# Converting two down chunks of every expert, and a new order of the expert units

### What is the reference?

```python
xn = _layernorm(x)
x = x + attention(xn, wq, wk, wv, tau, nu) + ffn(xn, gate_w, w_gate, w_up, w_down)
# ffn: 32 experts, the top 8 of them for each token
g = silu(einsum('th,ehi->eti', xt, w_gate))      # h 2048, i 768
u = einsum('th,ehi->eti', xt, w_up)
y = einsum('eti,eih->eth', g * u, w_down)
out = einsum('eth,te->th', y, full_w)
```

### What does the change do?

The 72 copies made during attention are no longer those of eight whole experts: they are chunks 7 and 8 of every expert, and chunk 6 of every fourth. The units of the experts stand in a new order. Before, the two halves of tile 0 and of the tiles 1 and 2 were spread among transposes and the units of the tiles 3 to 7; now nearly every unit of the tiles 0 to 2 has a unit of another kind or of a small tile beside it, the last two transposes swap their halves, and D units of the tiles 6 and 7 stand around the next expert's first G unit. So `h_sb` has two buffers. GpSimd's order of gathers, scatters and loads follows the new units; the down chunks of the next expert are issued after the last D unit, which now comes after that expert's first G unit.

```diff
-CV_STEP = 4
+CV_CHUNKS = [[(6, 4 * c)] + [(m, 4 * c + i) for i in range(4) for m in (7, 8)] for c in range(NCV)]
+CV_NO = {(ee, m): (c, k) for c, l in enumerate(CV_CHUNKS) for k, (m, ee) in enumerate(l)}
...
-        units += tr[0] + tr[1]
-        units += dn[0][:1] + tr[2] + dn[3] + dn[0][1:] + tr[3]
-        units += dn[1][:1] + tr[4] + dn[4] + dn[1][1:] + tr[5]
-        units += dn[5] + dn[2][:1] + tr[6] + dn[6] + tr[7] + dn[2][1:] + dn[7]
+        for kind, r, hf in DOWN_ORDER:
+            if kind == "D":
+                units.append(("D", ee, r, hf))
+            elif more:
+                units.append(("T", ee + 1, r, hf))
+        gu = [("G", ee + 1, ic, hf) for ic in range(NICC) for hf in range(2)] if more else []
+        units += [("D", ee, 6, 1), ("D", ee, 6, 0)] + gu[:1] + [("D", ee, 7, 0), ("D", ee, 7, 1)] + gu[1:]
     return units
...
+DOWN_ORDER = [(w[0], int(w[1]), "ab".index(w[2])) for w in (
+    "T0a T0b D0a T1b T1a D3b D0b T2a T2b D3a D1a T3b T3a D4b D1b T4a T4b D4a "
+    "D2a T5b T5a D5b D2b T6a T6b D5a T7b T7a").split()]
+POOL_ORDER = [(w[0], int(w[1])) for w in "R0 R1 S0 R2 S3 R3 S1 R4 S4 R5 S2 R6 S5 R7".split()]
...
-    h_sb = AT("h_sb", [128, NICC, NT, 128], BF16, offset=o + 136 * KB)
+    h_sb = [AT(f"h_sb{i}", [128, NICC, NT, 128], BF16, offset=o + (136, 182)[i] * KB) for i in range(2)]
...
+            load_gate_up(e, 1)
             for ee in range(NEXP):
-                if ee + 1 < NEXP:
-                    for m in range(NICC):
-                        e.wait_ge(S["unit_mm"], UNIT_NO[("G", ee, m, 1)] + 1)
-                        load_ring(e, ee + 1, m)
                 for what, r in POOL_ORDER:
...
                 if ee + 1 < NEXP:
-                    e.wait_ge(S["unit_mm"], UNIT_NO[("D", ee, D_ORDER[-1], 1)] + 1)
+                    e.wait_ge(S["unit_mm"], UNIT_NO[("D", ee, 7, 1)] + 1)
                     for m in range(NICC, RG):
                         load_ring(e, ee + 1, m)
+                scatter_y(e, ee, 6, bound_s)
+                scatter_y(e, ee, 7, bound_s)
+                if ee + 2 < NEXP:
+                    load_gate_up(e, ee + 2)
```

More of the change, by code:

```diff
@@ L113, in expert_units @@
 def expert_units():
-    units = []
-    for i in range(NT):
-        units += [("T", 0, i, 0), ("T", 0, i, 1)]
+    units = [("T", 0, i, hf) for i in range(NT) for hf in range(2)]
+    units += [("G", 0, ic, hf) for ic in range(NICC) for hf in range(2)]
     for ee in range(NEXP):
-        units += [("G", ee, ic, hf) for ic in range(NICC) for hf in range(2)]
         more = ee + 1 < NEXP
-        tr = [[("T", ee + 1, i, 0), ("T", ee + 1, i, 1)] if more else [] for i in range(NT)]
-        dn = [[("D", ee, i, 0), ("D", ee, i, 1)] for i in range(NT)]
-        units += tr[0] + tr[1]
-        units += dn[0][:1] + tr[2] + dn[3] + dn[0][1:] + tr[3]
-        units += dn[1][:1] + tr[4] + dn[4] + dn[1][1:] + tr[5]
-        units += dn[5] + dn[2][:1] + tr[6] + dn[6] + tr[7] + dn[2][1:] + dn[7]
-    return units
-D_ORDER = (3, 0, 4, 1, 5, 6, 2, 7)
-POOL_ORDER = (("R", 0), ("R", 1), ("R", 2), ("S", 3), ("S", 0), ("R", 3), ("R", 4), ("S", 4), ("S", 1), ("R", 5),
-              ("S", 5), ("R", 6), ("S", 6), ("R", 7), ("S", 2), ("S", 7))
+        for kind, r, hf in DOWN_ORDER:
[5 more added lines that the diff above has]
+        units += [("D", ee, 6, 1), ("D", ee, 6, 0)] + gu[:1] + [("D", ee, 7, 0), ("D", ee, 7, 1)] + gu[1:]
+    return units
+DOWN_ORDER = [(w[0], int(w[1]), "ab".index(w[2])) for w in (
+    "T0a T0b D0a T1b T1a D3b D0b T2a T2b D3a D1a T3b T3a D4b D1b T4a T4b D4a "
+    "D2a T5b T5a D5b D2b T6a T6b D5a T7b T7a").split()]
+POOL_ORDER = [(w[0], int(w[1])) for w in "R0 R1 S0 R2 S3 R3 S1 R4 S4 R5 S2 R6 S5 R7".split()]
 FIRST = first_schedule()
@@ L200, in build_nc @@
     vt_sb = A("vt_sb", [1, 16 * NEXP], I32)
-    sq_junk = [A(f"sq_junk{i}", [128, 512], BF16) for i in range(4)]
     auto_high = 229344 - nc.sbuf_bytes_remaining
-    B0 = 32 * KB
+    B0 = 28 * KB
     assert auto_high <= B0, f"autos too big: high water {auto_high}"
@@ L231, in build_nc @@
     ind_w = AT("ind_w", [128, 8 * NEXP, NT], BF16, offset=o + 124 * KB)
-    assert o3 + 29 * KB + 2560 <= 229344, o3
+    sq_junk = [AT(f"sq_junk{i}", [128, 512], BF16, offset=o3 + 29 * KB + 2560 + KB * i) for i in range(4)]
+    assert o3 + 33 * KB + 2560 <= 229344, o3
     ring = [AT(f"ring{i}", [128, 4096], BF16, offset=o + 8 * KB * i) for i in range(RG)]
@@ L282, in sync_program @@
                 e.wait_ge(S[f"rg_in{m}"], 16 * NEXP)
-            e.wait_ge(S["unit_mm"], UNIT_NO[("T", last, NT - 1, 1)] + 1)
+            e.wait_ge(S["unit_mm"], UNIT_NO[("T", last, NT - 1, 0)] + 1)
             for i in (6, 7):
@@ L322, in convert_chunk @@
         def convert_chunk(e, j):
-            c, m = j // RG, j % RG
-            dst = wbf_d[c, m]
+            c, k = j // 9, j % 9
+            m, ee = CV_CHUNKS[c][k]
+            dst = wbf_d[c, k]
             if m >= NICC:
                 dst = dst.rearrange("p (a c) -> p a c", c=C)
-            e.dma_start(out=dst, in_=chunk_of(CV_STEP * c, m)).then_inc(S[f"cv{c}"], 16)
+            e.dma_start(out=dst, in_=chunk_of(ee, m)).then_inc(S[f"cv{c}"], 16)
         def load_ring(e, ee, m):
             dst = ring[m][:]
[L331 to L334, removed]
+            if (ee, m) in CV_NO:
+                c, k = CV_NO[(ee, m)]
+                e.wait_ge(S[f"cv{c}"], 16 * 9)
+                src = wbf_d[c, k]
             else:
@@ L339, in load_ring, with load_gate_up @@
             e.dma_start(out=dst, in_=src).then_inc(S[f"rg_in{m}"], 16)
+        def load_gate_up(e, ee):
+            for m in range(NICC):
+                e.wait_ge(S["unit_mm"], UNIT_NO[("G", ee - 1, m, 1)] + 1)
+                load_ring(e, ee, m)
         def gather_rows(e, ee, r, bound):
@@ L430, in gpsimd_program @@
                     elif ee + 2 < NEXP:
+                        e.wait_ge(S["unit_mm"], UNIT_NO[("T", ee + 1, r, 0)] + 1)
                         e.wait_ge(S["unit_mm"], UNIT_NO[("T", ee + 1, r, 1)] + 1)
@@ L552, in pe_rows_tr @@
             pe_free(e, n)
-            if half == 0:
-                e.wait_ge(S[f"row_in{r}"], 16 * (ee + 1))
+            e.wait_ge(S[f"row_in{r}"], 16 * (ee + 1))
             for k in range(8):
@@ L582, in pe_down @@
             pe_free(e, n)
-            if hr == 0:
+            if r == 0 and hr == 0:
                 e.wait_ge(S["rel_v"], CUM_V[UNIT_NO[("G", ee, NICC - 1, 1)] + 1])
@@ L594, in pe_down @@
                         rw, dst = rw.shape_from_register(shape_w), dst.shape_from_register(shape_w)
-                    last = e.matmul(dst, lhsT=h_sb[:, ic, r, :], rhs=rw,
+                    last = e.matmul(dst, lhsT=h_sb[ee % 2][:, ic, r, :], rhs=rw,
                                     start=(ic == 0), stop=(ic == NICC - 1))
@@ L726, in act_y @@
                 e.wait_ge(S[f"y_st{r}"], 16 * ee)
-            elif r == D_ORDER[0] or r == 0:
+            else:
                 e.wait_ge(S["at_st0"], 16 * (NG // 2))
@@ L972, in dve_gate_up @@
             e.wait_ge(S["silu"], q + 1)
-            e.tensor_mul(h_sb[:, ic, :, hf * 64:(hf + 1) * 64], ga_sb[q % 2][:].rearrange("p (r t) -> p r t", t=64),
+            e.tensor_mul(h_sb[ee % 2][:, ic, :, hf * 64:(hf + 1) * 64], ga_sb[q % 2][:].rearrange("p (r t) -> p r t", t=64),
                          PQ[n % NSLOT][:, 512:1024].rearrange("p (r t) -> p r t", t=64)).then_inc(S["rel_v"], 1)
```

### What does the profiler show before the change?

The page is one execution under the profiler, slowest core; times in us unless marked ns, Lnnn a source line. Parts: engine busy times, 40 slices in busy tenths (PEclk is TensorE's granted clock), DMA queues, the critical chain, the costliest instruction groups (busy, mean ns, idle before and its releaser), DMA issues.

```text
span 3108.7 us, 69185 instructions; the slowest of 8 cores (3044.2 to 3108.7 us)
## 1 busy us (share of the span) xinstructions
PE 2459.5 (79%) x28492; PEld 1730.1 (56%) x28620; DVE 1407.9 (45%) x2802; ACT 1223.5 (39%) x2851; POOL 933.5 (30%) x1134
## 2 busy tenths in 40 slices
PE   4667889998897887887887888777887787797836
PEld 2344455455544665765666666555665675576512
DVE  4575554444443544544544444444444444444411
ACT  4424445454545433433433443343343343443300
POOL 1222222232222333423433333333333433332200
PEclk9889999999997898988888899887888797898968
DMA  9896989999999799899899899799799899989998
GB/s 233 165 123 73 130 111 119 127 122 125 119 122 201 145 176 205 196 176 192 202 185 177 219 172 192 195 180 181 203 187 182 201 193 180 227 178 181 213 330 296
DMA packets 155316, 554.54 MB, mean 178 GB/s; under 512 B 65024, under 2 KB 73600, under 8 KB 118656
## 3 DMA queue, kind: packets, MB, share of 16 engines
q0 software_dynamic: 136848, 470.15, 85.8%
q1 hardware_dynamic: 18160, 79.97, 8.1%
HBM read 927.48 MB, written 226.49 MB: 371 GB/s over the span
## 4 chain that ended last, share of the span: by engine, by line
PE 30%; DMA 26%; issue 22%; POOL 9%; ACT 5%; DVE 5%; another core or an unknown queue 1%; DVEq 1%; SPq 0%; POOLq 0%; ACTq 0%
DMA ring<-wd 20%; PE PQ L595 18%; PE PQ L575 6%; POOL std L366 5%; DMA yk_sb<-y_rows 3%; ACT xg L711 3%; DMA x_sb<-x 2%; PE PQ L466 2%; DVE y_sb L984 2%; ACT y_sb L730 2%; PE PQ L560 2%; POOL y_rows L349 1%; DVE xg L968 1%; PE PQ L635 1%
## 5 line engine op out<-in xcount | busy, mean ns | idle before, releaser
L595 PE MATMUL PQ<-ring,h_sb 128*128 128x0 bf16 (+1 forms) x6144 | 688.1, 251 | 305.7 <-DMA ring<-wd 164.0
L575 PE MATMUL PQ<-xg,ring 128*128 128x0 bf16 x12288 | 739.5, 225 | 16.8 <-issue 10.3
L575 PEld LDWEIGHTS PQ<-xg,ring 128*128 128x128 bf16 x12288 | 730.9, 101 | 21.6 <-issue 20.5
L595 PEld LDWEIGHTS PQ<-ring,h_sb 128*128 128x128 bf16 x6144 | 329.6, 102 | 578.6 <-issue 308.6
L466 PE MATMUL PQ<-wkv,xnT 128*128 128x512 bf16 x2048 | 492.2, 396 | 38.9 <-issue 27.5
L730 ACT ACTIVATE y_sb<-PQ,wsl_sb 128x1024 bf16<-128x1024 f32 x256 | 285.7, 1117 | 522.9 <-PE PQ L595 436.5
L968 DVE CAST xg<-PQ 128x1024 bf16<-128x1024 f32 x256 | 309.3, 1219 | 383.6 <-PE PQ L560 274.6
L973 DVE TENSOR_TENSOR h_sb<-ga_sb,PQ 128x512 bf16<-128x512 bf16 x384 | 263.7, 688 | 454.7 <-ACT ga_sb L720 443.3
L720 ACT ACTIVATE ga_sb<-PQ 128x512 bf16<-128x512 f32 x384 | 228.9, 597 | 514.8 <-PE PQ L575 455.7
L984 DVE TENSOR_SCALAR y_sb<-PQ,wsl_sb 128x1024 bf16<-128x1024 f32 x256 | 325.1, 1281 | 227.1 <-PE PQ L595 158.8
L349 POOL DMA_INDIRECT y_rows<-y_sb,ids_sb x256 | 256.4, 1001 | 472.1 <-DVE y_sb L984 307.2
(11 more groups left out here) (129 smaller groups left out, 1611.8 us busy)
## 6 DMA issues: line engine op xcount, KB each, us to landing
ring<-guw POOLq DMA_DIRECT2D x144, 1024.0 KB
ring<-wbf POOLq DMA_DIRECT2D x72, 1024.0 KB, 6.7
ring<-wd POOLq DMA_DIRECT2D x72, 1024.0 KB, 14.3
wbf<-guw POOLq DMA_DIRECT2D x48, 1024.0 KB, 33.2
yk_sb<-y_rows SPq DMA_DIRECT2D x8, 4096.0 KB, 20.8
x_sb<-x SPq DMA_DIRECT2D x24, 1024.0 KB, 16.3
wbf<-wd POOLq DMA_DIRECT2D x24, 1024.0 KB, 31.9
wkv<-wkv POOLq DMA_DIRECT2D x16, 1024.0 KB, 24.4
```

The source lines that it names most:

```text
L575: last = e.matmul(pair[:, b * 512:(b + 1) * 512].shape_from_register(shape_g), lhsT=ring[ic][:, icc * 256 + b * 128:icc * 256 + (b + 1) * ...
L595: last = e.matmul(dst, lhsT=h_sb[:, ic, r, :], rhs=rw, start=(ic == 0), stop=(ic == NICC - 1))
```

### How fast was the old version?

| | before |
|---|---|
| median of 3 runs | 3108.49 us (3106.95 to 3190.94) |
| profiled execution, its own time | 3110.54 us |
| its span on the slowest core (others from 3044.2) | 3108.7 us |
| PE busy | 2459.5 us, 79% |
| DVE, ACT, POOL busy | 45%, 39%, 30% |
| moved by the core's DMA engines | 554.54 MB, mean 178 GB/s |
| chain of waits: PE, DMA, issue | 30%, 26%, 22% of the span |

### What did the forecast say?

The prediction took the DMA engines to bound the expert stage, with 95 us of idle queue to win; some 70 us of it won gave 3108 - 70 = 3038 us, with a range of 2990 to 3090 us.

### Faster or slower?

Faster: a run takes 4.0% less time than it did.

The changed kernel takes 0.9600 of the time of the kernel before (95% interval 0.9559 to 0.9641), which is 3108.49 x 0.96 = 2984 us. The median of its four runs is 3011.9 us (2982.20 to 3122.97); the two slower ones had one die (cores 0 to 3 or 4 to 7) at a lower TensorE clock, and the comparisons leave such runs out. The profiled execution took 2984.56 us, and its slowest core 2982.6 us.

The account below looks back on a forecast made before the run.

Parts of the forecast that it names:

- The bound: Expert stage: DMA engines bound it, share 0.95 over 1905 us; the queue's own work, 1810 us, stays.
- The new order of units: Expert stage: should shorten the waits for ScalarE behind down, 127 us, which matters only where the queue doesn't bound.
- The size of the idle time: Expert stage: 0.05 of 1905, 95 us of idle queue, is all that can come off; some 70 us are won.
- The discount for experts with different numbers of tokens: Expert stage: experts differ in tokens and the ring is one expert deep, so only some 70 of 95 us are won.
- The wait for down's chunks: Expert stage: TensorE waits 164 us in 24 waits for down's chunks; most of it should go.
- The even spread: Expert stage: the change spreads the cheap loads over all experts, on the chunks that TensorE waits for, removing no bytes.
- The landing times: Expert stage loads: cheap ones take 6.7 us to landing against 14.3 us; down's later issue counted as covered by this.
- The other side: Down's later, queued loads make TensorE wait some 2 us more in each of 31 experts: 3170 us; slower by over 2%: 0.06.

### Why the prediction came out as it did

The main cause is that the DMA queue of the expert stage no longer runs empty. With the choice of the copied chunks alone, in the old order of units, the kernel takes 0.9601 of the time of before, and the full change takes 0.9600. The share of the DMA engines in the expert stage rises from 0.95 to 1.01, the stage falls from 1883.4 to 1766.3 us in the median of the cores, and the engines' work (share times length) stays at about 1800 us.

**The bound.** The prediction said that the DMA engines bound the expert stage and that only their idle time could be won. That held. With 31 float32 loads replaced by bfloat16 ones in the changed kernel, the expert stage of cores 4 to 7 became shorter by 93.5 us, about the queue time of the loads; on cores 1 to 3 it was 26 to 46 us, as TensorE and its other waits come next there. With 12 of TensorE's matmuls done twice in every expert, some 90 us of work, cores 4 to 7 took 2949.3 to 2965.7 us in the two fastest runs, no longer than without them. The new order of units, taken alone, cut TensorE's busy time on core 4 by 77 us and left the median at 3126.92 us beside 3127.09 us, so less TensorE time isn't what was won.

**The size of the idle time.** This step failed. The prediction took 1.00 for a full queue, so 0.05 of 1905, 95 us, for all that could be won, and counted on 70. Its own rows already spoke against the 95 us: it read about 19 us of idle queue at one copied expert, and eight of those make about 152 us. A full queue reads more than 1.00: it read 1.03 over the 105 us ahead of a copied expert in the kernel before, and 1.01 to 1.02 over the whole stage on all cores after. With 1.02 as the ceiling the idle time is 1905 - 1810 / 1.02 = 130 us, with 1.01 it is 113 us, and 119 us (the stage on core 4) to 126 us (the whole of the slowest core) were won. So the forecast of 3038 us was about 55 us too high. The 2984 us by the ratio lie just under its range of 2990 to 3090 us; that the median of all four runs, 3011.9 us, lies inside it is luck, as it stands between two runs near 2983 us and two of 3039 and 3123 us. The discount for experts with different numbers of tokens was for the most part not needed.

**The wait for down's chunks.** The prediction said that most of its 164 us would go. On that core 157.7 us stayed; on cores 0 to 3 it fell from 182 to 224 us to 35 to 60 us. So this step failed too. In a stage that is bound by the queue TensorE must wait for the queue somewhere, and the name of the wait doesn't say what can be won. On that core TensorE's shortening came from shorter other waits and from the clock, 0.90 instead of 0.86: its busy time is 63 us less for the same matmuls.

**The even spread.** The prediction gave two reasons in one sentence, the spread and that the copies are of the chunks TensorE waits for. They are worth different amounts. The same number of copies spread evenly over gate and up, with all of down as float32, shortened the expert stage by 68 us; spread over down it was 119 us. The profiles come from different chips, so the split is rough, and its reason is argued, not shown. TensorE's wait for down's chunks alone doesn't give it: with the copies of gate and up it was longer on cores 0 to 3 (127 to 150 us, against 10 to 55 us with those of down in the same order of units), but shorter on cores 4 to 7 (46 to 71 us against 98 to 127 us). What one core's trace of the gate and up copies shows is a queue that is empty for some us just ahead of down's loads. Down's three loads can be issued only when the last down unit is done. The six loads ahead of them hold 6 x 6.2 = 37 us of queue work as float32 and 4 x 6.2 + 2 x 3.2 = 31 us with two copies among them (estimates from 1 MB at 170 and at 320 GB/s), so with those copies the queue runs out sooner. The Trainium skill, "DMA: Bandwidth & Descriptors", section "Anatomy of one DMA — SWDGE (gpsimd) path", states that the DMA engines don't wait on semaphores, and that the wait is made by the sequencer that issues; the trace of the changed kernel agrees, as GpSimd spent 415 us on core 4 ahead of its loads of weights waiting for TensorE's gate and up units.

**The landing times.** 6.7 us and 14.3 us were read as the price of the two kinds of load. After the change the cheap ones took 23.5 us to landing. A landing time holds the queue ahead of the load. The ratio of the two prices came near by luck: 6.2 against 3.2 us by the rates, 170 and some 320 GB/s.

**The other side.** It was feared that down's loads, now issued one gate-up unit later, would make TensorE wait 2 us more in each expert. That isn't seen: stage medians of 1764.2 us with the old point of issue and 1766.3 us with the new one.

**The new order of units.** It was left with little weight, rightly. By itself it moved TensorE's waits on cores 4 to 7 from the evictions (ScalarE and VectorE emptying PSUM) to the queue (the wait for down's chunks was 246 us instead of 164 on core 4), and with the queue full it adds nothing that 0.9600 against 0.9601 could show. It may matter once the loads get cheaper, which no run tests: with 31 costly loads replaced, the slowest core had a DMA share of 0.94 and no wait for down's chunks.

### What carries over to other kernels?

Where a queue is the bound, take its idle time against the share it shows when it is really full, not against 1.00, and look for where it runs dry: at the loads whose buffers come free last. Spread cheap and costly loads so that no part of the cycle holds less queue work than the compute beside it takes. Here it was worth more to make the loads cheap whose buffers come free last; why is argued only. When an experiment's total doesn't move, compare it stage by stage, since two effects of 70 us can hide each other. When cores differ in how long an engine waits, look at them apart: the same extra work was free on four cores and not on the others.

### What did the hardware show that was not expected?

A small store on one queue was slowed by the shape of the packets on another. The 512 KB store of attention's result took, by core, a median of 45.8 to 46.9 us to landing beside copies of down's chunks, 54.0 to 55.5 us beside 48 of down and 24 of gate and up, 81.4 to 93.6 us beside 24 and 48, and 72.5 to 167.0 us beside gate and up alone (102.8 to 109.3 us on five of the eight cores). GpSimd's queue moved 99 to 111 MB in those 1000 us each time, but in packets, as the profile counts them, of about 4.4 KB with down's copies, 5.7 KB with 48 of down's, 7.5 KB in the mix of the kernel before, and 14.2 KB with those of gate and up (104.07 MB in 23656, 103.94 MB in 18250, 108.27 MB in 14462, 98.77 MB in 6962). The Trainium skill, "DMA: Bandwidth & Descriptors", section "Queues, rings and completion order", states that each engine takes turns between its queues by whole packets; longer packets of the neighbour would then mean a longer turn for every packet of the store, and the order of the four kernels fits. The size of a packet wasn't changed by itself here, so the cause is argued, not shown.
